# Selective scan in a language-model kernel: the decay tiles move from PSUM to SBUF, and part of the output mix moves into the scan's loop

## The diff under test

Every decay is written to SBUF, into two of the four chunks of the buffer `du` (step times u) that are not in use at that time: chunks 2 and 3 for tiles 0 to 15, 0 and 3 for tiles 16 to 31, 0 and 1 after that. So there are two decay slots throughout, and ScalarE waits for the scan two tiles back. The freed PSUM banks give the rows of B a second place for tiles 1 and 3, let the steps of chunks 2 and 3 be kept at other tiles, and hold the output mix, whose chunks 0 to 2 are now issued in pieces of two matmuls in tiles 51 to 62.

```diff
--- before.py
+++ after.py
@@ -133,14 +133,19 @@
 POOL_DRIVES = made_before(TILES_IN_SCAN, True)
 STEPS = NE * NT // 2
 DT_BANKS = (2, 6, 4, 4)
-SINGLE = 13
+DECAY_CHUNKS = ((2, 3), (0, 3), (0, 1), (0, 1))
+KEEP_THIRD = 16
+AT_END = 50
+IN_SECOND = (1, 3)
+KEEP_SECOND = 10
+ROWS_OVER = {0: None, 1: None, 2: 0, 3: 1, 4: 2}
 SOFTEN = (5, 6, 7, 8)
 FINISH = (10, 12)
 
 
 def decay_slot(k):
 
-    return 0 if k < SINGLE else k % 2
+    return DECAY_CHUNKS[k // NS][k % 2]
 
 
 def turn_plan(g):
@@ -391,13 +396,17 @@
                 return probs[:, slot, :, 0:cols]
             return probs[:, slot, :, :].rearrange("p r (h s) -> p (r h) s", h=2)[:, :, 0:cols]
 
-        b_bank = ps[:, 0:2, :].rearrange("p r s -> p (r s)")
-        decay = [ps[:, 2 + 2 * r:4 + 2 * r, :].rearrange("p r s -> p (r s)") for r in range(2)]
+        b_banks = [ps[:, r:r + 2, :].rearrange("p r s -> p (r s)") for r in (0, 4)]
+        decay = [du[:, c, :] for c in range(EC)]
         y_bank = ps[:, 6:8, :].rearrange("p r s -> p (r s)")
 
         def tile_bank(i):
 
             return ps[:, i // 2, (i % 2) * D:(i % 2 + 1) * D]
+
+        def mix_bank(i):
+
+            return ps[:, 2 + i // 2, (i % 2) * D:(i % 2 + 1) * D]
 
         def tap(j):
 
@@ -1018,11 +1027,8 @@
                     if n == 0:
                         act.wait_ge(delta_ready.sem, delta_ready.at(b, c + 1))
                         alone(act)
-                    if k == SINGLE:
-                        act.wait_ge(dt_pre.sem, dt_pre.at(b, NH * 3))
-                        alone(act)
-                    if k > 0:
-                        act.wait_ge(scan_ready.sem, scan_ready.at(b, k if k < SINGLE else k - 1))
+                    if k > 1:
+                        act.wait_ge(scan_ready.sem, scan_ready.at(b, k - 1))
                     nc.scalar.activation(decay[decay_slot(k)], delta[:, c, :], ACT.Exp,
                                          scale=neg_a[:, n, c:c + 1]).then_inc(decay_ready.sem, 1)
 
@@ -1031,7 +1037,7 @@
                     at = made_before(k, True)
                     act.wait_ge(b_rows_mm.sem, b_rows_mm.at(b, k + 1))
                     act.wait_ge(drive_pooled.sem, drive_pooled.at(b, at - 1))
-                    nc.scalar.activation(b_rows[:, at % 2, :], b_bank, ACT.Copy).then_inc(b_copied.sem, 1)
+                    nc.scalar.activation(b_rows[:, at % 2, :], b_banks[k in IN_SECOND], ACT.Copy).then_inc(b_copied.sem, 1)
 
                 decay_of(0)
                 keep_step(1)
@@ -1042,14 +1048,14 @@
                     nc.scalar.activation(y[:, c, :], y_bank, ACT.Copy).then_inc(y_out.sem, 1)
 
                 for k, (c, n) in enumerate(SCAN_TILES):
-                    if k == SINGLE // 2 - 1:
-                        keep_step(2)
-                    if k + LEAD == SINGLE:
-                        keep_step(3)
                     if k + LEAD + 1 < TILES_IN_SCAN and BY_POOL[k + LEAD + 1]:
                         copy_b(k + LEAD + 1)
                     if k + LEAD < TILES_IN_SCAN:
                         decay_of(k + LEAD)
+                    if k == KEEP_SECOND:
+                        keep_step(2)
+                    if k == KEEP_THIRD:
+                        keep_step(3)
                     if c > 0 and n == 1:
                         complete_y(c - 1)
                     if c + 1 < EC and n in SOFTEN:
@@ -1285,10 +1291,11 @@
 
                 def state_rows(k):
 
-                    if k > 0:
-                        wait_b_used(pe, b, k - 1)
+                    over = ROWS_OVER.get(k, k - 1)
+                    if over is not None:
+                        wait_b_used(pe, b, over)
                     for half in range(NH):
-                        last = mm(ps[:, half, :], pick_state[:, SCAN_TILES[k][1], :],
+                        last = mm(ps[:, 4 * (k in IN_SECOND) + half, :], pick_state[:, SCAN_TILES[k][1], :],
                                   bc_parts[:, half * HALF:(half + 1) * HALF], start=True, stop=True)
                     last.then_inc(b_rows_mm.sem, 1)
 
@@ -1317,13 +1324,13 @@
                 def mix_bias(pairs):
 
                     for p in pairs:
-                        mm(ps[:, p, :], ones_bf[:, :],
+                        mm(ps[:, 2 + p, :], ones_bf[:, :],
                            bias[:, 2 * NE, :].unsqueeze(1).to_broadcast([BIAS_ROWS, 2, D]), start=True, stop=False)
 
                 def mix(e, tiles):
 
                     for i in tiles:
-                        last = mm(tile_bank(i), y[:, e, i * P:(i + 1) * P],
+                        last = mm(mix_bank(i), y[:, e, i * P:(i + 1) * P],
                                   (out_w if i < NT // NH else out_w_turned)[:, e, :], start=False,
                                   stop=(e == EC - 1 and i % 2 == 1))
                         if e == EC - 1 and i % 2:
@@ -1335,8 +1342,8 @@
                 pe.wait_ge(bc_split.sem, bc_split.at(b, 1))
                 alone(pe)
                 state_rows(0)
+                state_rows(1)
                 project_step(1, 1)
-                state_rows(1)
                 state_rows(2)
                 pe.wait_ge(dt_pre.sem, dt_pre.at(b, NH))
                 alone(pe)
@@ -1345,25 +1352,25 @@
                         state_rows(k + LEAD + 1)
                     if k > 1:
                         add_share(k - 2)
-                    for c, first in ((2, 1), (3, SINGLE // 2)):
+                    for c, first in ((2, 3), (3, KEEP_SECOND + 2)):
                         if first <= k < first + 4:
                             part = k - first
+                            if part == 0 and c == 2:
+                                wait_b_used(pe, b, IN_SECOND[-1])
+                                alone(pe)
                             if part == 0 and c == 3:
                                 pe.wait_ge(dt_pre.sem, dt_pre.at(b, NH * 2))
                                 alone(pe)
                             project_step(c, part // 2, range(2 * (part % 2), 2 * (part % 2) + 2))
-                    if k == TILES_IN_SCAN - 2:
-                        wait_b_used(pe, b, TILES_IN_SCAN - 1)
+                    if k == AT_END + 1:
                         pe.wait_ge(y_out.sem, y_out.at(b, EC - 1))
+                        pe.wait_ge(scan_ready.sem, scan_ready.at(b, AT_END))
                         alone(pe)
-                        mix_bias(range(2))
-                        for e in range(EC - 1):
-                            mix(e, range(NT // 2))
-                        pe.wait_ge(scan_ready.sem, scan_ready.at(b, TILES_IN_SCAN - 1))
-                        alone(pe)
-                        mix_bias(range(2, 4))
-                        for e in range(EC - 1):
-                            mix(e, range(NT // 2, NT))
+                    if AT_END < k <= AT_END + (EC - 1) * NT // 2:
+                        pair, e = divmod(k - AT_END - 1, EC - 1)
+                        if e == 0:
+                            mix_bias((pair,))
+                        mix(e, (2 * pair, 2 * pair + 1))
                 add_share(TILES_IN_SCAN - 2)
                 add_share(TILES_IN_SCAN - 1)
 
@@ -1881,13 +1888,12 @@
                         alone(dve)
                     dve.wait_ge(b_rows_mm.sem, b_rows_mm.at(b, k + 1))
                     dve.wait_ge(scan_ready.sem, scan_ready.at(b, k + 1 - RING))
-                    tt(drive[k % RING], du[:, SCAN_TILES[k][0], :], b_bank, ALU.mult).then_inc(drive_made.sem, 1)
+                    tt(drive[k % RING], du[:, SCAN_TILES[k][0], :], b_banks[k in IN_SECOND], ALU.mult).then_inc(drive_made.sem, 1)
 
                 make_drive(0)
                 for k, (c, n) in enumerate(SCAN_TILES):
                     if k == 1:
                         make_drive(1)
-                    if k == 2:
                         make_drive(2)
                     if k > 1 and k + LEAD < TILES_IN_SCAN and not BY_POOL[k + LEAD]:
                         make_drive(k + LEAD)
@@ -1906,7 +1912,7 @@
                 def add_product(made):
                     def add(p):
                         dve.wait_ge(made.sem, made.at(b, p + 1))
-                        tt(all_h[:, p * HALF:(p + 1) * HALF], all_h[:, p * HALF:(p + 1) * HALF], ps[:, p, :], ALU.add)
+                        tt(all_h[:, p * HALF:(p + 1) * HALF], all_h[:, p * HALF:(p + 1) * HALF], ps[:, 2 + p, :], ALU.add)
                     return add
 
                 layer_norm(b, 1, add_product(mix_mm))
```

## What the kernel has to compute

```python
A = -jnp.exp(A_log)
delta = jax.nn.softplus(jnp.einsum('ble,fe->blf', u, dt_w) + dt_b)
Bt = jnp.einsum('ble,ne->bln', u, Bp_w) + Bp_b
Ct = jnp.einsum('ble,ne->bln', u, Cp_w) + Cp_b

def step(h, inp):
    d_, b_, c_, u_ = inp
    dA = jnp.exp(d_[..., None] * A)
    h = dA * h + (d_ * u_)[..., None] * b_[:, None, :]
    y = jnp.einsum('ben,bn->be', h, c_)
    return (h, y)
...
y = ys.transpose(1, 0, 2) + u * Dskip
return jnp.einsum('ble,de->bld', y, out_w) + out_b
```

## Where the time went without the edit

| | |
|---|---|
| time, median of 3 runs | 5142.61 us (5138.75 to 5145.97) |
| the profiled execution's own time | 5150.18 us |
| its span | 5148.3 us |
| mean granted TensorE clock | 0.869 |
| VectorE busy over the span | 3924.9 us (76%) |
| GpSimd busy over the span | 2323.7 us (45%) |
| ScalarE busy over the span | 2201.1 us (43%) |
| TensorE matmuls busy over the span | 4343.1 us (84%) |

### Its profile

How to read it: one execution, slowest core, us unless ns; L and a number is a source line. 1 busy time by engine, 2 the same in 40 slices (tenths; PEclk the granted TensorE clock), 3 DMA queues, 4 the chain that set the end, 5 groups by cost and what they waited for, 6 DMA issues and landing times.

```text
span 5148.3 us, 70454 instructions
## 1 busy us (share of the span) xinstructions
PE 4343.1 (84%) x20739; PEld 1932.9 (38%) x20739; DVE 3924.9 (76%) x6749; ACT 2201.1 (43%) x2939; POOL 2323.7 (45%) x1526
## 2 busy tenths in 40 slices
PE   6878998788978888788987889879898788988986
PEld 2316342263413534144341633316333163422633
DVE  6797768877598776977669776797767977688774
ACT  1452355424454244532545325452354423554243
POOL 1593117831286312952139522494116931178312
PEclk8879898798978899788997889879898788987998
DMA  6350424414243222423134231441414404244042
GB/s 210 132 179 36 77 70 155 166 40 77 72 159 138 65 52 96 168 105 79 39 120 172 77 79 44 143 168 51 91 64 139 172 36 75 70 154 170 30 87 70
DMA packets 189136, 531.26 MB, mean 103 GB/s; under 512 B 23772, under 2 KB 68160, under 8 KB 181248
## 3 DMA queue, kind: packets, MB, share of 16 engines
q1 hardware_dynamic: 180312, 502.16, 31.9%
q0 software_dynamic: 8368, 23.73, 1.4%
HBM read 457.92 MB, written 67.11 MB: 102 GB/s over the span
## 4 chain that ended last, share of the span: by engine, by line
PE 43%; DVE 22%; issue 18%; POOL 8%; ACT 4%; DVEq 3%; DMA 1%; SPq 1%; POOLq 0%; ACTq 0%
POOL buf_scan L819 6%; DVE part_max L2032 5%; PE ps L1449 5%; DVE buf_scan L1903 5%; PE ps L1540 5%; PE ps L1261 4%; PE ps L1481 3%; PE ps L1522 3%; PE ps L1387 3%; PE ps L1213 2%; PE ps L1407 2%; DVE buf_du L1927 2%; PE ps L1235 2%; PE ps L1326 2%; PE ps L1281 2%
## 5 line engine op out<-in xcount | busy, mean ns | idle before, releaser
L819 POOL TENSOR_TENSOR buf_scan<-buf_scan,buf_decay 128x1024 f32<-128x1024 f32 x512 | 1195.3, 2355 | 153.4 <-DVE buf_scan L1903 153.4
L2032 DVE TENSOR_REDUCE part_max<-ps 128x1 f32<-128x512 f32 (+3 forms) x1216 | 730.0, 656 | 193.9 <-PE ps L1484 119.7
L1026 ACT ACTIVATE ps<-buf_delta,neg_a 128x1024 f32<-128x1024 f32 x512 | 572.5, 1118 | 679.6 <-DVE buf_scan L1903 676.1
L1117 ACT ACTIVATE buf_decay<-ps 128x1024 f32<-128x1024 f32 (+2 forms) x640 | 593.8, 938 | 593.8 <-PE ps L1522 591.0
L1301 PE MATMUL ps<-buf_scan,ident 64*64 64x512 f32 x4096 | 761.1, 827 | 36.0 <-POOL buf_scan L819 35.0
L864 POOL TENSOR_SCALAR_AFFINE_SELECT buf_decay<-buf_decay 128x256 f32<-128x256 f32 (+1 forms) x384 | 190.0, 498 | 1139.1 <-ACT buf_decay L1117 1137.8
L1291 PE MATMUL ps<-w_v,pick_state 96*128 96x512 bf16 x1024 | 419.6, 502 | 322.8 <-DVE xT L1884 170.7
L1903 DVE TENSOR_TENSOR_SCAN buf_scan<-ps,xT 128x1024 f32<-128x1024 f32 x256 | 581.2, 2280 | 25.1 <-ACT ps L1026 25.1
L1903 DVE TENSOR_TENSOR_SCAN buf_scan<-ps,xn 128x1024 f32<-128x1024 f32 x256 | 581.8, 2280 | 16.6 <-ACT ps L1026 16.2
L1291 PEld LDWEIGHTS ps<-w_v,pick_state 96*128 96x128 bf16 x1024 | 68.8, 105 | 920.0 <-DVE xn L1884 370.1
L1540 PE MATMUL ps<-buf_decay,buf_du 128*32 128x512 f32 (+3 forms) x3072 | 327.8, 499 | 11.2 <-POOL buf_decay L864 10.7
(11 more groups left out here) (264 smaller groups left out, 7322.2 us busy)
## 6 DMA issues: line engine op xcount, KB each, us to landing
buf_decay<-c_rows_dram SPq DMA_DIRECT2D x512, 512.0 KB, 3.9
buf_u<-qk_parts SPq DMA_DIRECT2D x192, 128.0 KB, 5.2
buf_decay<-sorted_h_dram SPq DMA_DIRECT2D x27, 640.0 KB, 5.8
sorted_out_dram<-buf_scan SPq DMA_DIRECT2D x27, 640.0 KB, 3.3
w_stream<-in_w_moe SPq DMA_DIRECT2D x8, 2048.0 KB, 10.0
w_stream<-w_sorted SPq DMA_DIRECT2D x8, 2048.0 KB, 7.7
buf_y<-in_c_trig SPq DMA_DIRECT2D x8, 2048.0 KB, 9.0
buf_delta<-w_sorted SPq DMA_DIRECT2D x9, 1792.0 KB, 8.8
```

The lines of the kernel that those rows point to most:

```text
L819: nc.gpsimd.tensor_tensor(scan[:, k % RING, :], scan[:, k % RING, :], c_rows[:, k % RING, :], ALU.mult).then_inc(read_out.sem, 1)
L1026: nc.scalar.activation(decay[decay_slot(k)], delta[:, c, :], ACT.Exp, scale=neg_a[:, n, c:c + 1]).then_inc(decay_ready.sem, 1)
L1117: nc.scalar.activation(probs_view(n % PROBS, cols, heads), heads_view(2 + 2 * (n % SLOTS), cols, heads), ACT.Exp, scale=float(DH) ** -0.5) ...
L2032: nc.vector.tensor_reduce(part_max[:, i, s0 // HALF, heads[0]:heads[-1] + 1], raw_view(bank, cols, heads), AX_X, ALU.max)\
```

## Forecast, written ahead of the run

The prediction took VectorE, busy 198.75 of 220 us, to set the scan stage; alternation with GpSimd would add 860 to 990 us in eight passes, less 50 us from the earlier mix: 6010 us, range 5720 to 6150.

## Timing with the edit

Change in run time: +15.7%.

The changed kernel takes 5953.01 us (5945.68 to 5959.05), the kernel before beside it 5143.24 us: 1.1575 times as long, 95% interval 1.1555 to 1.1595. It is slower by 810 us.

What follows compares the result with a forecast made beforehand.

Steps and rivals of the forecast that it cites:

- The exclusion: In the scan stage, a scan with two SBUF inputs and GpSimd products reading SBUF wait for each other instead of overlapping.
- The sum of turns: Scan stage: 64 scans and GpSimd's 190 us in turn make 319 to 336 us, adding 107 to 124 us per pass.
- The overlap at the hand-over: Between scan and GpSimd turns: each of 128 hand-overs may overlap by 0.13 us, giving 319 instead of 336 us.
- The tail: End of each pass: the earlier output mix lets the last shares start sooner, gaining 5 to 6 us, 50 us in all.
- VectorE's own products hide under GpSimd: Scan stage: VectorE's own products run during GpSimd's turns and add nothing to the sum per pass.
- The second decay slot's gain disappears: First 13 tiles of a pass: the second decay slot shortens waits that vanish under the alternation; no size given.
- The other side, 5080 us: Scan operands not held up by GpSimd; the tail's 50 us plus early waits bring 5080 us; faster given 0.10.
- some early waits: Early in the scan stage: waits saved if GpSimd does not hold up the scan, counted towards 5080 us; no separate size.

## Review

### Why the prediction was right, and by how much its terms were off

The main cause: with the decay in SBUF, the scan on VectorE has two SBUF inputs, and it and GpSimd's instructions that read SBUF hold each other up and run in turn. Both engines were nearly full in this stage, 199 and 190 of 220 us a pass, and had been overlapped. They now alternate: a pair of scan and product takes 4.30 us, a scan mostly 3.26 or 4.4 us instead of 2.28 us, a product mostly 4.34 instead of 2.36 us. The scans of a pass last 312.6 instead of 209.3 us; over the eight passes that costs 829 us, of which 25 us come back behind the scans, and 810 us were measured. Two runs show it. The kernel before with the decays moved to SBUF and nothing else changed took 6007.48 us. The changed kernel with GpSimd's arithmetic in this stage replaced by memsets, which read nothing, took 5037.41 us, with every scan back at 2.28 us, while the same memsets left the kernel before at 5142.58 us.

- **The exclusion was read from one short instruction.** In the trace of before a 128x2 product of two SBUF operands on VectorE took 0.37 us under a GpSimd product and ended just behind it, and 0.16 us elsewhere. The same happens once in each of the eight passes (0.37 to 0.38 us), always at the same place. That it carries over to the scan instruction was an inference, and the runs bear it out. The Trainium skill (SBUF — State Buffer, Who interferes with whom) says that a VectorE instruction with two SBUF inputs contends with a GpSimd instruction that reads SBUF and not with one that only writes it, and that the order of issue decides which of the two is blocked. The memset run agrees (2281 ns a scan), and so does the changed kernel's timeline, where whichever started second was the longer for it.
- **The sum of turns.** 64 scans of 2.28 us and GpSimd's 190 us in turn were put at 319 to 336 us, from the first scan to the last product, 107 to 124 us more than before. Measured: 175.22 to 492.26 us, 317 us, and 105 us more. So 105 us lies just below the sum's own 107. The overlap at the hand-over was under-sized: the period is 4.30 us where 2.28 + 2.355 make 4.635 us, so each of two hand-overs overlaps by 0.17 us on average, not 0.13 us. With 0.17 us the sum is 146 + 190 - 128 x 0.17 = 314 us. The middle of the forecast was 10 us a pass too high, 84 us in eight. The tail was credited with some 25 to 30 us too much, which is luck that offsets part of it, and so the forecast of 6010 us lay only 57 us above the measured 5953 us.
- **VectorE's own products hide under GpSimd.** Right: their 1.19 us lie inside GpSimd's turn, and the pair's period has no room for them.
- **The tail: 5 to 6 us a pass from the earlier output mix, 50 us in all.** Over-sized for this kernel, and in its own sum: the two times that it is read from, 390.35 and 385.8 us, lie 4.6 us apart, 36 us in eight. The shares did start right behind the last product, as forecast, at 492.40 after 492.26 us. Undoing the pieces alone cost 3.6 us in the first pass (5983.81 against 5953.01 us in all), and the stretch behind the scans shrank by 2.6 us only against the kernel before. GpSimd, one product behind, ends 4.4 us after the last scan (2.7 us before), and TensorE meets the last chunk's mix at a granted clock of 0.50 instead of 1.00. With the memsets, where GpSimd keeps up, the gain was 5.4 us in the first pass and 5.0 us on average.
- **The second decay slot's gain disappears.** Not quite: with the decays in SBUF but the old waits of the first 13 tiles, the old place of the rows of B and the old tiles for the kept steps, the scans of a pass lasted 316.3 us, 3.7 us more than with the whole change, all of it before the sixteenth tile (76.8 against 73.0 us). What each of these three gives was not separated.
- **The other side, 5080 us, if GpSimd did not hold up the scan.** With the memsets in both kernels the change gains 105 us, not 60: the beginning alone became 6.4 us faster in the first pass (59.35 to 52.94 us from the first scan's start to the sixteenth's) and 61 us over the eight, which the forecast had as "some early waits". The opportunity was thus larger than seen, and the exclusion took more than eight times as much: 810 us lost and 105 us not gained.

Left open: whether a GpSimd instruction with a single SBUF input would hold the scan itself up as the product with two does; this wasn't tried. The trace of the kernel before shows it for a shorter VectorE product (last section).

### What to carry to other kernels

Before an operand of a VectorE instruction moves from PSUM to SBUF, count its SBUF inputs and look at what GpSimd does beside it: two engines that are each busy for 90% of a stage and overlap today become the sum of both if they exclude each other. The sign of it in a trace is that the instructions of both engines last longer, in a fixed period a little under the sum of the two, and that the extra time counts as busy. A small instruction that already sits in such a pair somewhere in the kernel can hint at the outcome before anything is built, as the 128x2 product did here.

### What the runs showed of the hardware that was not expected

- The turns overlap a little: the pair's period is 4.30 us for instructions of 2.28 and 2.355 us, so the next one gets going about 0.17 us before the recorded end of the one in front. Part of that is no gain of the hand-over: in the kernel before, two scans in a row took 4.47 us, so that the second started 2.19 us after the first, and GpSimd's three products in a row took 6.97 us, 2.31 us from one start to the next. Against 2.19 + 2.31 = 4.50 us the pair saves 0.20 us.

```profile
336.77 4.47 DVE L1903 TENSOR_TENSOR_SCAN buf_scan<-ps,xn 128x1024 f32<-128x1024 f32 x2
```

- A GpSimd instruction with a single SBUF input holds up a VectorE product of two SBUF operands too. In the attention stage of the kernel before, such a product of 128x256 takes 0.43 us with GpSimd idle and 0.57 us when it starts 0.11 us behind a GpSimd select that reads one tile; it ends 0.28 us behind the select. This is so in each of the eight passes.

```profile
687.86 0.43 DVE L2042 TENSOR_TENSOR xT<-buf_scan 128x256 f32<-128x256 f32 x1
...
690.36 0.57 DVE L2042 TENSOR_TENSOR xT<-buf_scan 128x256 f32<-128x256 f32 x1
...
690.25 0.41 POOL L864 TENSOR_SCALAR_AFFINE_SELECT buf_decay<-buf_decay 128x256 f32<-128x256 f32 x1 [1.08 <-ACT buf_decay L1117]
```

- Moving TensorE's late work to earlier gaps left it at a granted clock of 0.50, the lower of its two levels, in the short tail (1.00 with the work kept there), and the matmuls of the last chunk took 3.78 instead of 1.99 us for the same eight records. The earlier work still won: the stretch behind the scans took 9.39 against 13.02 us.
